# Macaron block on one Trainium2 core: values' products, an empty place and the mixes change heads within an FFN step

**Profiler page.** How to read it: one execution, slowest core, us unless ns; L and a number is a source line. 1 busy time by engine, 2 the same in 40 slices (tenths; PEclk the granted TensorE clock), 3 DMA queues, 4 the chain that set the end, 5 groups by cost and what they waited for, 6 DMA issues and landing times. The chain is left out here.

```text
span 4056.3 us, 75739 instructions
## 1 busy us (share of the span) xinstructions
PE 3692.9 (91%) x20775; PEld 1705.9 (42%) x20775; DVE 2987.4 (74%) x4752; ACT 2654.9 (65%) x5756; POOL 482.9 (12%) x1050
## 2 busy tenths in 40 slices
PE   4999999999999994999999997899999999999996
PEld 2333333333333332666666664333333333333332
DVE  4777777777777765888888887677777777777775
ACT  1677777777777763555555554477777777777774
POOL 0000000110101001111221221000001110100101
PEclk6899999999999997999999998699999999999997
DMA  4333333333333332111111111333333333333331
GB/s 95 61 66 68 61 64 65 66 69 66 65 65 61 68 68 80 39 45 42 45 44 42 45 44 46 63 66 63 67 65 65 65 69 67 62 68 64 65 64 51
DMA packets 209137, 247.74 MB, mean 61 GB/s; under 512 B 33611, under 2 KB 116063, under 8 KB 208991
## 3 DMA queue, kind: packets, MB, share of 16 engines
q1 hardware_dynamic: 208990, 246.07, 30.0%
HBM read 49.98 MB, written 8.27 MB: 14 GB/s over the span
## 5 line engine op out<-in xcount | busy, mean ns | idle before, releaser
L740 DVE TENSOR_REDUCE ffn_neg_max<-ffn_score 128x2 f32<-128x1024 f32 (+1 forms) x1920 | 1875.3, 1005 | 573.7 <-PE ffn_score L556 559.4
L645 ACT ACTIVATE ffn_probs<-ffn_shifted 128x512 f32<-128x512 f32 x3072 | 1717.3, 595 | 577.3 <-PE ffn_shifted L572 561.6
L572 PE MATMUL ffn_shifted<-ffn_queries,ffn_keys 50*128 50x512 f32 x3072 | 1252.1, 469 | 21.8 <-ACT ffn_probs L645 17.5
L556 PE MATMUL ffn_score<-ffn_keys,ffn_queries 48*128 48x512 f32 x3072 | 1145.2, 454 | 3.3 <-DVE ffn_neg_max L740 3.3
L556 PEld LDWEIGHTS ffn_score<-ffn_keys,ffn_queries 48*128 48x128 f32 x3072 | 471.4, 189 | 872.7 <-issue 443.2
L586 PE MATMUL ffn_mix<-ffn_probs,ffn_values 128*32 128x512 f32 x6144 | 811.0, 612 | 1.3 <-ACT ffn_probs L645 0.2
L572 PEld LDWEIGHTS ffn_shifted<-ffn_queries,ffn_keys 50*128 50x128 f32 x3072 | 506.8, 187 | 144.1 <-ACT ffn_probs L645 93.7
L1358 ACT ACTIVATE a_probs<-a_score,a_neg_max 128x128 f32<-128x128 f32 (+3 forms) x512 | 264.5, 526 | 231.4 <-DVE a_neg_max L1461 231.4
L858 POOL TENSOR_TENSOR ffn_neg_parts<-ffn_neg_max,ffn_zero 128x8 fp32r<-128x8 f32 x384 | 76.7, 200 | 2582.3 <-DVE ffn_neg_max L740 2582.3
L1239 PE MATMUL a_score<-a_k_rot,a_q_rot 128*128 128x128 f32 (+3 forms) x1024 | 346.3, 454 | 7.0 <-DVE a_k_rot L1454 6.4
L1461 DVE TENSOR_REDUCE a_neg_max<-a_score 128x1 f32<-128x128 f32 (+3 forms) x512 | 220.2, 480 | 64.6 <-PE a_score L1241 64.4
(11 more groups left out here) (141 smaller groups left out, 3725.7 us busy)
## 6 DMA issues: line engine op xcount, KB each, us to landing
ffn_keys<-ffn_k_parts SPq DMA_DIRECT2D x576, 128.0 KB, 3.8
ffn_queries<-ffn_q_parts SPq DMA_DIRECT2D x576, 128.0 KB, 3.8
a_q_swap<-a_q_raw SPq DMA_DIRECT2D x256, 64.0 KB, 2.0
a_k_swap<-a_k_raw SPq DMA_DIRECT2D x256, 64.0 KB, 2.0
ffn_w_qk<-folded_weights SPq DMA_DIRECT2D x96, 129.0 KB, 2.1
ffn_w_node<-folded_weights SPq DMA_DIRECT2D x96, 128.5 KB, 3.5
ffn_w_v<-folded_weights SPq DMA_DIRECT2D x96, 64.0 KB, 3.0
ffn_queries<-ffn_neg_rows SPq DMA_DIRECT2D x384, 8.0 KB
```

What stands on the lines that cost most here:

```text
L556: mm = pe.matmul(score_bank[i], q[rows, j % 4, i * P:(i + 1) * P].bitcast(F32R), k[rows, j % 4, :].bitcast(F32R), start=True, stop=True)
L572: pe.matmul(shifted_bank[i % 2][:, :], k[rows, h % 4, i * P:(i + 1) * P].bitcast(F32R), q[rows, h % 4, :].bitcast(F32R), start=True, stop= ...
L645: act.activation(probs[g][:, h % 4, i, :], shifted_bank[i % 2][:, :], ACT.Exp).then_inc(exp_done, 1)
L740: dve.tensor_reduce(neg_max[u % 2][:, col + n:col + n + width], score_pair[p][:, n * S:(n + width) * S].rearrange("p (c k) -> p c k", c=wi ...
```

**Starting point.**

| what | before |
|---|---|
| median of three runs | 4052.89 us |
| profiled execution: its own time, its span | 4058.08 us, 4056.3 us |
| busy share of the span: TensorE, VectorE, ScalarE, GpSimd | 91%, 74%, 65%, 12% |
| mean granted clock of TensorE, as a share of full speed | 0.958 |
| shifted products, scores, mixes: busy us | 1252.1, 1145.2, 811.0 |
| maxima on VectorE, exponentials on ScalarE: busy us | 1875.3, 1717.3 |

**Computes.**

```python
def _mha(q, k, v, wq, wk, wv, wo):
    ...
    scores = jnp.einsum('bqhd,bkhd->bhqk', qh, kh) / jnp.sqrt(jnp.asarray(dh, q.dtype))
    attn = jax.nn.softmax(scores, axis=-1)
    ctx = jnp.einsum('bhqk,bkhd->bqhd', attn, vh).reshape(B, S, d)
    return ctx @ wo
...
for c in range(NUM_NOD):
    ...
    q = ew[c, 0] * (nodes[in_q] @ We[eq] + be[eq])
    k = ew[c, 1] * (nodes[in_k] @ We[ek] + be[ek])
    v = ew[c, 2] * (nodes[in_v] @ We[ev] + be[ev])
    o = _mha(q, k, v, Wq[c], Wk[c], Wv[c], Wo[c])
    nodes[c] = act_w[c] * o + q
```

**Change tried.** The job numbers are the heads in which the jobs stand. The values' products go from head 0 to head 6 of the same step, and the place without a job from head 6 to head 0, and with it the early turn of maxima. The mixes keep their order and stand at the ends of other heads: two in heads 1 and 7, one in heads 0, 2, 3 and 5, none in 4 and 6 (before, two in head 6, one in heads 0, 1, 2, 3, 5 and 7, none in 4). The copy of the first four mixes goes from head 4 to head 3; that of the other four stays in head 0 of the next step.

```diff
-        JOB_V, JOB_TURN_1, JOB_CTX, JOB_K, JOB_NODE, JOB_Q, JOB_NONE, JOB_TURN_0 = range(8)
-        MIX_AT = ((0,), (1,), (2,), (3,), (), (4,), (5, 6), (7,))
+        JOB_NONE, JOB_TURN_1, JOB_CTX, JOB_K, JOB_NODE, JOB_Q, JOB_V, JOB_TURN_0 = range(8)
+        MIX_AT = ((0,), (1, 2), (3,), (4,), (), (5,), (), (6, 7))
+        MIXED_AT = (3, 0)
...
             def mixed_out(step, t, j):
 
-                if j == 0 and runs(t, -2):
+                if j == MIXED_AT[1] and runs(t, -2):
                     st, tt, g = step.at(-2), (None if t is None else t - 2), 1
-                elif j == 4 and runs(t, -1):
+                elif j == MIXED_AT[0] and runs(t, -1):
                     st, tt, g = step.at(-1), (None if t is None else t - 1), 0
                 else:
                     return
```

**Outcome.** The kernel now needs 1.1% more time.

The changed kernel takes 4100.41 us (median of 4, 4094.74 to 4104.49), against 4056.01 us (4 runs, 4047.05 to 4059.52) of the kernel before. The ratio is 1.0112, 95% interval 1.009 to 1.0134: 44 us slower. The profiled execution took 4104.49 us, its span is 4102.7 us, and the mean granted clock is 0.957 (0.958 before).

A forecast was written before the change was run, and what follows sets the result against it. TensorE, running steps in program order, was taken to bound the changed stages. First head minus 0.3, seventh plus 1.1 minus 1.1, eighth plus 0.6, fourth plus 0.1 to 0.2 were put at about 0.3 us times 96: 4083 us, range 4035 to 4118.

The forecast's parts named there:

- The wait of the turned maxima for GpSimd goes: Seventh head: the maxima's turn waits 1.1 us for GpSimd once a step; the change takes that away.
- the first head stays bound by ScalarE: First head: last shifted product still waits for the second exponential behind the mix's copy, 2.17 us behind the head's start.
- First head, minus 0.3 us: First head: only the turn of the maxima, with its wait for the values' copy, comes free: minus 0.3.
- Seventh head, plus 1.1 for the values and minus 1.1 for the wait: Seventh head: gains the values' products, about 1.1 us of TensorE, and loses the 1.1 us GpSimd wait.
- Eighth head, plus 0.6: Eighth head: loses about 0.6 us, as two ScalarE copies and no mix precede it; sized from 1.33 against 0.66.
- Fourth head, plus 0.1 to 0.2: Fourth head: the mix's copy now stands before the second exponential, costing 0.1 to 0.2 us.
- the sum: All heads of a step together: about 0.3 us a step slower, times 96, 30 us.
- The way to the other side: Eighth head's loss mostly hidden, fourth head loses nothing: about 0.3 us a step comes free, 4024 us.

**Why the prediction was right.**

Main cause: the change leaves the seventh of a step's eight heads, which now has the values' products, without a mix behind it. A mix is about a microsecond of TensorE's work in which ScalarE catches up; without it the shifted products of the eighth head (those that ScalarE exponentiates through two banks) wait for a free bank, and the head takes about 0.55 us longer, in each of 96 steps. With one mix put back behind the values the kernel took 4066.31 us, ratio 1.0036 to the kernel before, where the changed one has 1.0112. The rest is the fourth head, 0.23 us a step, and against both stands a gain of about 0.2 us from the jobs' new places: with those alone the kernel took 4050.89 us, ratio 0.9987, and at the same granted clock it was 13 to 19 us faster than the kernel before.

The forecast was 4083 us and slower; 4100.41 was measured, inside the range. Point by point:

- The wait of the turned maxima for GpSimd goes: yes, 19.7 us to none in 600 us of TensorE's list. That this brings little because the first head stays bound by ScalarE, which does an exponential, the mix's copy and the second exponential there: yes. The last shifted product still starts 2.17 us behind the head's start. With the copy moved behind the second exponential this became 1.68 us, and the kernel took 4065.22 us.
- First head, minus 0.3 us: minus 0.39 (4.06 to 3.67).
- Seventh head, plus 1.1 for the values and minus 1.1 for the wait (that was its longest case; 19.7 us in 20 cases is 0.99 us each): plus 0.18, worked out as 2.79 less 4.46 plus the 1.85 us of the two mixes that left. With the jobs moved and the mixes left in place the head grew by the same 0.18 (4.46 to 4.64). The turn of the maxima now stands behind the values in the shared bank and waits for ScalarE to copy them out; the forecast had left this out.
- Eighth head, plus 0.6: plus 0.55, worked out as 4.51 less 3.10 and less 0.86 for the mix that came. The nearest stretch of the trace before, the head behind the nodes' product that also had no mix in front of it, gave the right size. The reason was put partly on ScalarE's copies of the values and the maxima in front of it. They are not needed for the loss: with the mixes moved and the values left in the first head, no values' copy stands there, and at full clock the eighth head still took 4.64 us, 0.68 more than its mixes account for.
- Fourth head, plus 0.1 to 0.2 for the mix's copy now in front of its second exponential: plus 0.23 (3.37 to 3.60), in every kernel with the mixes in their new places, and not in the one with the old. It was read from the traces and not tried by itself.
- Left out: the two mixes stood back to back and cost 1.85 us; in the second and eighth head they add 0.86 each, a gain of 0.13. That this and the seventh head's 0.18 nearly cancel is luck.

These terms make 0.44 us a step, and 96 steps 42 us; the difference of medians is 44.

The step that was off is the sum. The terms as forecast (minus 0.3, 0, plus 0.6, plus 0.1 to 0.2) add up to 0.4 to 0.5 us a step, but the sum was put at 0.3, without a reason. With its own terms the forecast would have said 4091 to 4101 us. The way to the other side (the eighth head's loss hidden, none in the fourth) did not happen: both losses came in full.

One thing the forecast could not size is TensorE's granted clock. With the jobs' places alone, the heads' lengths give a gain of about 20 us and the medians only 6, at a granted clock of 0.956 against 0.959. With the mixes alone moved, the kernel took 4260.71 us, 204 us more than before and far more than its waits, since the granted clock fell to 0.922 over the run; in the changed kernel it is 0.957 (0.958 before), which is some 12 us more at the lower level (two times the missing share of the span), at most 6 us of time.

**What to carry to other kernels.**

- A wait that the profile lists costs only what it adds behind the slowest chain of its stretch. Here the same wait for GpSimd stood in the first head (15 us in 600 us) or not, and the head took 2.6 us to its mix either way. Before removing a wait, ask which other wait ends last once it is gone.
- Work on the bounding engine may be the cover in which another engine drains its queue through a small ring of banks. The two mixes behind the seventh head were such a cover; taking them out exposed ScalarE.
- Size each term from the nearest stretch of the trace that already has the new form, then add the terms as they stand.

**What the runs showed of the hardware.**

TensorE's granted clock can fall within a busy stretch, after waits that are short. In the kernel with only the mixes moved, the seventh and eighth head held a wait of 1.09 us, one of 0.23 and single products instead of pairs (828.22 to 830.10 in its timeline above), and TensorE was busy for 1.49 of the seventh head's 2.58 us, where the other heads of that step have 96% or more. Just behind that, products ran at the lower of the two levels, 1.2 instead of 2.4 GHz: the granted clock is 1.00 in the seventh head and 0.72 in the eighth, and the turn of sums that follows at 830.53 took 0.98 us. A step earlier the fall came a little later: the turn at 799.22 still took 0.66 us, and the two mixes behind it, at 800.81, took 3.19. TensorE was busy for 94% and 93% of the FFNs' two windows (180 to 1480 and 2660 to 4000 us) all the same. In the changed kernel, with waits of 0.2 to 0.5 us, the same windows are nearly undisturbed:

```profile
180.00:1480.00 1300.00, 1233.96 (x6861) 494.24 (x6854) 935.16 (x1114) 927.59 (x1843) 126.88 (x394) 0.99 0.34 64
2660.00:4000.00 1340.00, 1272.89 (x7080) 510.11 (x7079) 965.88 (x1150) 957.82 (x1904) 130.20 (x406) 0.99 0.33 64
```

The granted clock is 0.99 in both. The Trainium skill's page "TensorE: Matmul & The Clock Gate", Part 1, says that the throttled state is the default and activity releases it; the trace agrees so far as the fall follows the thinnest stretch of the step. The kernel before has the same wait in its seventh head, with two mixes right behind it, and 1.00 and 0.99 in the two windows; which part of the thin stretch brings the fall was not tried. So a loss of 0.5 us a step became over 2 us a step, which no sum of waits would have shown.
